# GpSimd's low-part subtractions placed behind duplication, logits and slots, and feed-forward quarters taken in the order 1, 3, 0, 2

## What was changed

GpSimd's list is changed in three places: the subtraction of step 6 comes after `duplicate` (which needs `norm3`), that of step 7 waits until the logits are finished, and that of step 0 waits until the slots of `place` are. On TensorE `wo_acc` of step 6 moves from before the key projection to behind it. The gelu of the quarters runs in the order 1, 3, 0, 2 and so do the high and low parts and the second product; `scores` of step 4, which writes the banks of quarters 1 and 3, waits for two gelus instead of four, and the projections that write the other two banks wait for the third and the fourth. The last sequence's tail keeps the old order.

```diff
+        FF_ORDER = (1, 3, 0, 2)
...
-            def ffn2(b, out):
-                for f in range(NF):
-                    pe.wait_ge(g_lo, b * NF + f + 1)
+            def ffn2(b, out, order=FF_ORDER):
+                for n, f in enumerate(order):
+                    pe.wait_ge(g_lo, b * NF + n + 1)
...
                 if p == 4 and not first:
-                    pe.wait_ge(gelu_sb, b * NF)
+                    pe.wait_ge(gelu_sb, b * NF - 2)
                 scores(g)
...
-                    a_read = {2: [(x1_sb, b)], 5: [(y2_sb, b)], 7: [(lg_sb, b)]}.get(p, [])
+                    a_read = {2: [(x1_sb, b)], 4: [(gelu_sb, b * NF - 1)], 5: [(y2_sb, b)], 7: [(lg_sb, b)]}.get(p, [])
...
-                if p in (5, 6):
+                if p == 5:
                     wo_acc(g - 2)
...
-                    b_read = {5: [(s3_sb, b)], 6: [(x3T_sb, b)]}.get(p, [])
+                    b_read = {4: [(gelu_sb, b * NF)], 5: [(s3_sb, b)], 6: [(x3T_sb, b)]}.get(p, [])
...
-                if g > 1 and p not in (1, 5, 6):
+                if g > 1 and p not in (1, 5):
                     wo_acc(g - 2)
...
-                        gelus(b - 1, range(NF), (bkA, bkE, bkB, bkF))
+                        gelus(b - 1, FF_ORDER, (bkA, bkE, bkB, bkF))
...
                 if b > 0:
+                    if b > 1:
+                        pool.wait_ge(rt_sb, b - 1)
                     ot_low(b * PAIRS - 2)
...
                     rstds(2, b - 1)
+                    duplicate(b - 1)
                     ot_low(b * PAIRS + 4)
-                    duplicate(b - 1)
+                    pool.wait_ge(lg_st, 2 * b)
                     ot_low(b * PAIRS + 5)
```

More of the change, by code:

```diff
@@ L539, in ffn1 @@
                 split3(out[:, :], wf1, blk(f), h2T, ALLT).then_inc(ff1_mm, 1)
-            def ffn2(b, out):
-                for f in range(NF):
-                    pe.wait_ge(g_lo, b * NF + f + 1)
+            def ffn2(b, out, order=FF_ORDER):
+                for n, f in enumerate(order):
+                    pe.wait_ge(g_lo, b * NF + n + 1)
                     g = [gT[0][:, f, :], gT[1][:, f, :]]
-                    mm = split3(out[:, :], wf2, blk(f), g, ALLT, first=(f == 0), last=(f == NF - 1))
+                    mm = split3(out[:, :], wf2, blk(f), g, ALLT, first=(n == 0), last=(n == NF - 1))
                 mm.then_inc(ff2_mm, 1)
@@ L882, in _ @@
             pe.wait_ge(gelu_sb, b * NF + 2)
-            ffn2(b, R)
+            ffn2(b, R, range(NF))
             layer2(4)
@@ L1294, in low2, with g_high @@
                 low(h2T[1][:, :], h232, h2T[0][:, :]).then_inc(h2_lo, 1)
-            def g_high(b, fs):
-                for f in fs:
-                    dve.wait_ge(gelu_sb, b * NF + f + 1)
+            def g_high(b, ns):
+                for n in ns:
+                    f = FF_ORDER[n]
+                    dve.wait_ge(gelu_sb, b * NF + n + 1)
                     dve.tensor_copy(gT[0][:, f, :], g32[f]).then_inc(g_hi, 1)
@@ L1816, in duplicate, with g_low @@
                 pool.tensor_copy(routed[:, :, 1, 0:D], routed[:, :, 0, 0:D]).then_inc(dup_sb, 1)
-            def g_low(b, fs):
-                for f in fs:
-                    pool.wait_ge(g_hi, b * NF + f + 1)
+            def g_low(b, ns):
+                for n in ns:
+                    f = FF_ORDER[n]
+                    pool.wait_ge(g_hi, b * NF + n + 1)
                     pool.tensor_tensor(gT[1][:, f, :], g32[f], gT[0][:, f, :].bitcast(F32), ALU.subtract
```

## What the kernel has to compute

```python
x = L0_attn_x                                  # 8 sequences, 512 tokens, 128 features
a = x + linear_attention(layernorm(x))         # 16 heads of 64, cumulative, phi = elu + 1
a = a + gelu(layernorm(a) @ Wf1) @ Wf2         # 128 -> 512 -> 128
x = layernorm(x + a)
gate = softmax(x @ gate_w + gate_b)            # 8 experts, the best 2 of each token
...
y = relu(x @ w1[e] + b1[e]) @ w2[e] + b2[e]    # weighted by the gate, summed over the two
x = layernorm(x + (x + y))
```

## Baseline

| what | value |
|---|---|
| time, median of 3 runs | 668.25 us |
| profiled execution, its span | 668.88 us, 667.1 us |
| busy share: TensorE, VectorE, ScalarE, GpSimd | 96%, 79%, 68%, 44% |
| chain that ended last: TensorE, VectorE, ScalarE | 67%, 24%, 3% |
| `norm3` (L1256, tile `routed`), one of its four pieces: shortest, median, longest | 332, 336, 1354 ns |
| subtraction in `logits` (L1322), 8 in all: shortest, median, longest | 191, 1086, 1086 ns |
| copy of the row numbers in `place` (L1355), 8 in all: shortest, median, longest | 165, 578, 584 ns |
| one sequence: GpSimd's `oT_lo` of steps 6, 7 and 0 (L1826) starts at | 238.11, 245.81, 252.23 us |
| the same sequence: `norm3`, logits subtraction and copy on VectorE start at | 237.86, 246.04, 252.96 us |
| the same sequence: last slot of `place` read by GpSimd's scatter, first product of `wo_acc` in step 0 | 255.07, 255.73 us |

### One profiled run, no edit

One profiled execution on the slowest core, in us unless ns is written; L12 is line 12 of the kernel. 1 busy time (PEld: TensorE's weight loads), 2 busy tenths in 40 slices (PEclk: granted clock), 3 DMA queues, 4 the chain that ended last, 5 costly groups with the idle time before them and its releaser, 6 DMA issues.

```text
span 667.1 us, 23417 instructions
## 1 busy us (share of the span) xinstructions
PE 639.9 (96%) x9380; PEld 545.6 (82%) x9380; DVE 527.4 (79%) x1540; ACT 455.0 (68%) x894; POOL 290.5 (44%) x313
## 2 busy tenths in 40 slices
PE   7999999999999999999999999999989999999994
PEld 6788878787888878787877888787779999999983
DVE  6877788887798788888877886888788778666684
ACT  5665786679568776866785677677646666666656
POOL 6500115235334423452353244234516767766675
PEclk9999999999999999999999999999999999999998
DMA  6450010011101000100111010001041234354536
GB/s 205 149 103 2 3 33 19 18 35 34 33 12 57 18 19 19 50 18 18 34 35 33 11 38 6 18 20 34 2 115 37 74 100 129 105 153 136 165 132 194
DMA packets 46956, 40.31 MB, mean 60 GB/s; under 512 B 9152, under 2 KB 41536, under 8 KB 46848
## 3 DMA queue, kind: packets, MB, share of 16 engines
q1 hardware_dynamic: 37264, 25.78, 13.8%
q0 software_dynamic: 4784, 10.39, 4.6%
q10 hardware_dynamic: 4800, 2.62, 1.4%
HBM read 23.12 MB, written 15.66 MB: 58 GB/s over the span
## 4 chain that ended last, share of the span: by engine, by line
PE 67%; DVE 24%; ACT 3%; issue 3%; DMA 1%; POOL 1%; DVEq 0%; SPq 0%; ACTq 0%; POOLq 0%
PE banks_o L813 10%; DVE work L1385 4%; PE banks_sc L630 4%; DVE work L1369 3%; PE bank_u L590 3%; PE bank_q L469 3%; PE bank_u L643 3%; PE banks_o L597 3%; PE bank_q L473 3%; PE bank_q L470 3%; PE banks_sc L517 2%; PE banks_sc L469 2%; DVE routed L1256 2%; PE banks_o L622 2%; PE banks_sc L473 2%
## 5 line engine op out<-in xcount | busy, mean ns | idle before, releaser
L1836 POOL DMA_INDIRECT routed_rows<-routed,slot x64 | 63.3, 988 | 55.7 <-issue 26.3
L924 ACT ACTIVATE work<-bank_u 128x384 f32<-128x384 f32 x64 | 31.5, 492 | 68.5 <-PE bank_u L643 68.1
L1385 DVE TENSOR_TENSOR work<-banks_sc,causal 128x1024 f32<-128x1024 f32 x64 | 77.7, 1214 | 0.0
L813 PE MATMUL banks_o<-w,work 128*128 x624 | 76.2, 275 | 0.1
L1826 POOL TENSOR_TENSOR oT_lo<-o_raw,oT_hi 128x512 fp32r<-128x512 f32 x28 | 36.2, 1292 | 87.5 <-ACT oT_hi L924 87.5
L813 PEld LDWEIGHTS banks_o<-w,work 128*128 128x128 f32 x624 | 73.0, 192 | 0.5 <-issue 0.3
L1369 DVE SCALAR_TENSOR_TENSOR work<-bank_q,work 128x512 f32<-128x512 f32 x64 | 43.7, 683 | 20.8 <-ACT work L992 20.3
L1821 POOL TENSOR_TENSOR gT_lo<-work,gT_hi 128x512 fp32r<-128x512 f32 x28 | 37.1, 1346 | 48.9 <-DVE gT_hi L1299 48.9
L630 PE MATMUL banks_sc<-work 64*64 64x128 f32 (+1 forms) x2048 | 54.9, 245 | 3.0 <-DVE work L1369 1.6
L1369 DVE SCALAR_TENSOR_TENSOR work<-bank_k,work 128x512 f32<-128x512 f32 x64 | 44.0, 688 | 15.4 <-ACT work L998 15.3
L630 PEld LDWEIGHTS banks_sc<-work 64*64 64x64 f32 x2048 | 49.1, 134 | 4.6 <-issue 3.3
(11 more groups left out here) (341 smaller groups left out, 1956.9 us busy)
## 6 DMA issues: line engine op xcount, KB each, us to landing
work<-in_L_attn_x SPq DMA_DIRECT2D x16, 256.0 KB, 2.9
xg_more<-routed_rows SPq DMA_DIRECT2D x20, 132.0 KB, 2.2
work<-routed_rows SPq DMA_DIRECT2D x19, 132.0 KB, 2.2
stage<-in_L_ffn_w SPq DMA_DIRECT2D x8, 256.0 KB, 2.7
moe_input<-routed SPq DMA_DIRECT2D x8, 256.0 KB, 2.2
work<-moe_input ACTq DMA_DIRECT2D x8, 256.0 KB
v_aug<-expert_results SPq DMA_DIRECT2D x4, 512.0 KB, 6.3
out<-work SPq DMA_DIRECT2D x6, 256.0 KB, 4.0
```

The source lines that it names most:

```text
L813: mm = pe.matmul(Y[t % 2][:, blk(k)], hTe[t % 2][:, f, blk(k)], w2[:, bass.ds(e[t] * F + f * D, D)], start=(f == 0), stop=(f == NF - 1))
L1385: dve.tensor_tensor(am_all.rearrange("p (x m) s -> p x (m s)", m=2), sc_banks.rearrange("p (x s) -> p x s", s=2 * P), causal[:, :, :].rear ...
L1836: pool.indirect_dma_start(rows_d, bass.IndirectOffsetOnAxis(slot[:, k, c:c + 1], 0), routed[:, c, k, :], None).then_inc(sct, 16)
```

## Expected

TensorE was taken to bound the first part, a change paying only where it stands still. Waits 6.5 plus gelus 2.0 minus new waits 2.2 gave 6.3 us less, 662.0 us, range 658.5 to 665.5.

## Timing with the edit

New time over old: 0.9837, so faster.

The changed kernel takes 657.09 us, the median of 4 runs (656.04 to 659.35), against 668.29 us before, the median of 4 runs with one more than above; the ratio is 0.9837, with a 95% interval of 0.981 to 0.9864. That is 11.2 us less. The profiled execution is the slowest of the four, 659.35 us; its span is 657.6 us.

A forecast was written before the change was run, and what follows sets the result against it.

The forecast's parts named there:

- The hold itself: Step 7: VectorE's logits subtraction, 0.19 us at its shortest, takes 1.09 us, seemingly held until GpSimd's subtraction is done.
- TensorE's waits for the norm and for the chosen experts: Behind the norm and the logits: both delays are longer than these waits, so both vanish, 6.5 us in all.
- On the path is only what TensorE waits for: Of about 2.3 us a sequence freed on VectorE, only TensorE's waits count: norm 3.6 us, chosen experts 2.9 us.
- a cost of 1.2 us in step 0: Step 0: GpSimd's subtraction ends near 255.9 us, wo_acc would start at 255.73; 0.2 us lost, six times.
- The cost of step 6: Step 6: key projection waits for the transposed norm, wo_acc comes close to its low part; 0.15 us, seven times, 1.0 us.
- The gelus: Step 4: scores wait for two gelus instead of four, so 0.29 us should go, seven times, 2.0 us.
- The way to the other side: Steps 0 and 6: low parts late by a whole subtraction, 1.28 us in 13 places, 16.6 us; time 676 us.

## Looking back

### Why the prediction had the right sign and too small a size

The main cause of the measured gain is that VectorE is no longer held by GpSimd where TensorE waits for VectorE. A 128x512 subtraction on GpSimd takes 1.28 us. VectorE's subtraction of the logits, a piece of the norm and a copy of 128x8 numbers that fell into such a time ended, in the sequence read, 0.04, 0.09 and 0.03 us after GpSimd's did. With GpSimd's subtractions behind them the logits subtraction went from 1.09 to 0.19 us, the four pieces of the norm from 2.12 to 1.11 and the copy from 0.58 to 0.165. An added subtraction on GpSimd that nobody waits for, on tiles of its own, held the logits subtraction at 0.75 us and cost 0.42 us a sequence, as much as letting GpSimd's real subtraction of step 7 start as soon as its input is there; the kernel took 659.57 us with it and 657.09 without, and in the traces the last scores start 2.5 us later with it. For the norm and the copy no such operation was added; there the ends that agree, and for the norm the old order put back, are the evidence. The ways behind the three freed operations gave 3.6 + 4.5 + 0.8 = 8.9 of the 11.15 us by which the kernel's first part became shorter (the 3.6 after a new cost of 1.4 in step 6), and the order of the quarters about 2.0.

The Trainium skill bears on this in "SBUF — State Buffer", section "SBUF: two separate sides": the port pair that VectorE and GpSimd share "is an exclusive lock, not a bandwidth split", which the one that starts first keeps for its whole instruction; on VectorE's side it concerns operations in a two-port mode, or with two inputs in SBUF if GpSimd's operation reads SBUF. The traces agree for the logits subtraction, which has two inputs in SBUF: in the kernel before, it ended at 247.13 us and GpSimd's, which reads SBUF, at 247.09. The copy and the pieces of the norm have one tensor input and were held too; in which mode they ran no trace shows.

Point by point, with the kernel's first part 11.15 us shorter against 6.3 us forecast:

- The hold itself, read from one logits subtraction of 1.09 us inside GpSimd's 1.28 us, was right, and so was the forecast that TensorE's waits for the norm and for the chosen experts vanish.
- The step that failed first: "On the path is only what TensorE waits for: 3.6 us for the norm and 2.9 us for the chosen experts". The place was right and the size was not. These are waits of matmuls, counted from the modelled end of the matmul ahead, and that lies too late: the three transpositions ahead of the norm's are shown as taking 0.55 us, yet the norm's, when not held, start 0.38 us after those do. The starts give 0.71 us a sequence for the norm where the wait showed 0.54, and 0.60 for the chosen experts where it showed 0.48. The value projection, which waits for the causal mask that VectorE applies behind the held logits, stood outside the forecast and added the rest of what the way to step 0 gained: 0.15 us, so 0.75 us in all and 4.5 us instead of 2.9. With GpSimd's order and the place of `wo_acc` in step 6 as before, and all else changed, the kernel took 660.92 us; without GpSimd's wait for the logits, and all else changed, 660.26; the last scores start 3.8 and 2.5 us later than in the changed kernel.
- The second step that failed: a cost of 1.2 us in step 0, where the subtraction was thought to end after `wo_acc` wants it. The time of the slots was read from the start of GpSimd's scatter, at 255.07 us. VectorE's own row of the slots ends 0.88 us sooner, at 254.19. After the change GpSimd starts at 248.65 us and is done at 249.93, half a microsecond ahead of `wo_acc` at 250.46; step 1 became 0.09 us shorter instead, 0.8 us in all: with the copy free the mask is ready sooner, and the value projection of step 0 no longer waits for it.
- The cost of step 6 was forecast as 0.15 us a sequence, 1.0 us, a size for which no row stood. It is there, as a wait of the key projection for the transposed norm: from the norm's transposition to the value projection it is 2.80 us where it was 2.60, 1.4 us over seven sequences. For its low part, done at 236.96 us, `wo_acc` at 237.43 did not wait. The norm's gain net of it is 3.6 us, where 2.6 was forecast.
- The gelus were forecast at 0.29 us a sequence and 2.0 us in all. Steps 4 and 5 gave 1.7 + 0.3 = 2.0 us. That the total fits is partly luck: step 4 gained 0.30 us in six sequences and nothing in the last, and the 0.3 us of step 5 were not forecast. The order of the quarters alone shortened the first part by 2.2 us (a ratio of 0.996).
- The way to the other side, low parts that come a whole subtraction late, did not happen: TensorE's matmuls wait once for a low part of GpSimd, 0.3 us, in the last sequence.

The misses add up: 1.0 for step 6 with the norm, 1.6 for step 0, 2.0 for step 1 (1.2 forecast as lost, 0.8 gained), and 0.2 in the first sequence, where only the place of `wo_acc` changes: 4.8 us of the 11.15 - 6.3 = 4.85 that were missing.

### What to carry to other kernels

When a short VectorE operation on SBUF takes far longer than its own shortest time, look whether GpSimd was at work and whether the two ends agree; if so, move the GpSimd work to where VectorE reads PSUM (the mask took its usual 1.21 us beside it here), and mind only the places where TensorE waits. Size such a gain by the starts of TensorE's instructions: here the idle time shown ahead of matmuls was too small (0.54 us where starts gave 0.71) and the waits of the weight loads too large (0.76 us there, and 0.33 where starts gave 0.15). Take the time at which data are ready from the row that writes them, not from the one that reads them next. Two such moves may overlap: here GpSimd's wait for the logits was worth 0.75 us a sequence with step 6 in its old order and 0.42 us with the new one.

### What was not expected of the hardware

Not every VectorE operation is held. In the kernel before, while GpSimd made low parts from 221.97 to 224.61 us, VectorE's reciprocal of 128x8 in SBUF took 0.20 us, and the mask, which reads PSUM and SBUF, 1.21 us, as elsewhere:

```profile
221.97 2.64 POOL L1821 TENSOR_TENSOR gT_lo<-work,gT_hi 128x512 fp32r<-128x512 f32 x2 [5.88 <-DVE gT_hi L1299]
...
222.35 0.20 DVE L1398 RECIPROCAL rden<-den 128x8 f32<-128x8 f32 x1
222.59 0.69 DVE L1400 TENSOR_TENSOR work<-banks_o,rden 128x512 f32<-128x512 f32 x1
223.19 1.21 DVE L1385 TENSOR_TENSOR work<-banks_sc,causal 128x1024 f32<-128x1024 f32 x1
```

And a hold can go where it costs nothing: with the quarters' low parts ending when they do after the change, the low part of an expert's weights on VectorE (two inputs in SBUF) takes 1.125 us in the mean, where it took 0.865, and no step became longer for it.
